# L1 attention: maxima of eight units in one instruction, a ring of two, ten of 64 units on ScalarE

**Profile.** One profiled execution on the slowest core, in us unless ns is written; L12 is line 12 of the kernel. 1 busy time (PEld: TensorE's weight loads), 2 busy tenths in 40 slices (PEclk: granted clock), 3 DMA queues, 4 the chain that ended last, 5 costly groups with the idle time before them and its releaser, 6 DMA issues. The chain is left out here.

```text
span 10048.4 us, 187067 instructions
## 1 busy us (share of the span) xinstructions
PE 8145.5 (81%) x76884; PEld 4885.9 (49%) x76884; DVE 7005.4 (70%) x10524; ACT 4663.9 (46%) x10721; POOL 5541.9 (55%) x5545
## 2 busy tenths in 40 slices
PE   4899899999999998477788888887767688888837
PEld 2666566656666665222222222223332577777732
DVE  7898888740000677678999999995454578888852
ACT  5333444444444434233677877784333333333322
POOL 0077777777777000174566666676243077777740
PEclk7999899989998999588899999997667589999966
DMA  5000100010001000100000000000100022222210
GB/s 182 22 24 25 58 27 25 26 38 23 23 23 37 31 24 4 35 2 1 3 2 2 2 2 2 2 2 1 1 1 1 13 44 45 51 45 45 46 51 9
DMA packets 275177, 251.33 MB, mean 25 GB/s; under 512 B 204433, under 2 KB 258449, under 8 KB 268628
## 3 DMA queue, kind: packets, MB, share of 16 engines
q1 hardware_dynamic: 97012, 219.26, 6.7%
q0 software_dynamic: 177312, 20.11, 3.4%
HBM read 178.16 MB, written 60.82 MB: 24 GB/s over the span
## 5 line engine op out<-in xcount | busy, mean ns | idle before, releaser
L2507 POOL DMA_INDIRECT sorted<-by_row_rows,r_pos x2112 | 2086.7, 988 | 2170.6 <-ACT e_xt L1354 1096.2
L2661 POOL DMA_INDIRECT sorted<-r_rows,r_pos x2112 | 2142.8, 1015 | 1153.2 <-issue 642.7
L2180 DVE TENSOR_TENSOR a_top<-bank,a_k 128x2048 f32<-128x2048 f32 x896 | 1972.5, 2278 | 8.5 <-ACT a_qs L2235 6.9
L2960 PE MATMUL bank<-g_parts,g_hot 128*128 128x256 bf16 x11088 | 1326.2, 286 | 250.0 <-issue 136.1
L2943 POOL DMA_INDIRECT g_g<-table,g_el x1188 | 1169.9, 985 | 362.3 <-issue 362.3
L2960 PEld LDWEIGHTS bank<-g_parts,g_hot 128*128 128x128 bf16 x11088 | 1133.0, 103 | 443.0 <-issue 144.1
L2382 PE MATMUL bank<-a_top,sc_pick_row 128*32 128x512 f32 x7168 | 953.2, 616 | 307.0 <-DVE a_top L2180 291.4
L2622 DVE TENSOR_TENSOR_SCAN r_work<-r_hit,r_base 128x528 f32<-128x528 bf16 (+4 forms) x1028 | 1072.8, 1044 | 33.6
L615 PE MATMUL bank<-f_space,f_proj 128*128 128x512 f32 x2048 | 988.3, 610 | 90.7 <-ACT f_space L752 82.5
L847 DVE TENSOR_TENSOR f_qa<-f_qa,bank 128x512 f32<-128x512 f32 x128 | 82.2, 684 | 1354.5 <-PE bank L624 1141.1
L2228 ACT ACTIVATE a_over<-a_k,a_qs 128x64 f32<-128x64 f32 x4096 | 1021.4, 337 | 0.0
(11 more groups left out here) (587 smaller groups left out, 11825.1 us busy)
## 6 DMA issues: line engine op xcount, KB each, us to landing
f_wm<-folded SPq DMA_DIRECT2D x16, 4608.0 KB
sorted<-r_rows,r_pos POOLq DMA_INDIRECT x2112
sorted<-by_row_rows,r_pos POOLq DMA_INDIRECT x2112, 2.1
g_near<-near SPq DMA_DIRECT2D x231, 128.0 KB
states<-g_st SPq DMA_DIRECT2D x33, 768.0 KB, 4.0
g_g<-table,g_el POOLq DMA_INDIRECT x1188
fp_raw<-t_modes SPq DMA_DIRECT2D x4, 2304.0 KB, 15.4
folded<-fp_turned SPq DMA_DIRECT2D x16, 576.0 KB, 9.3
```

The costliest lines, as they stand in the source:

```text
L2180: v.tensor_tensor(top[:, n % RD].rearrange("p q (h s) -> p q h s", s=S), q, kk, ALU.max).then_inc(top_done, 1)
L2507: p.indirect_dma_start(out=self.dst, out_offset=bass.IndirectOffsetOnAxis(ap=self.idx[:, k:k + 1], axis=0), in_=self.rows[:, k, :], in_off ...
L2661: p.indirect_dma_start(out=self.dst, out_offset=bass.IndirectOffsetOnAxis(ap=self.pos[:, at:at + 1], axis=0), in_=self.rows[:, part % 2, a ...
L2960: last = pe.matmul(out, hot[:, n % HB, k, j * P:(j + 1) * P], parts[:, k, s].rearrange("p f i -> p (f i)"), start=(k == 0 and s == 0), sto ...
```

**Starting point.**

| what | before |
|---|---|
| time, median of three runs | 10064.79 us |
| span of the profiled execution | 10048.4 us |
| busy over the span: TensorE, VectorE, ScalarE, GpSimd | 81%, 70%, 46%, 55% |
| from the first to the last maximum (L2180) | 4819.3 to 6842.7 us |
| busy from 5800 to 6800 us: PE, DVE, ACT, POOL | 851.73, 993.92, 798.72, 700.23 us |
| granted TensorE clock there, share of full speed | 0.99 |

**Reference program.**

```python
h = h + _L1_attn_ref(_layernorm(h, axis=-1), wqv_w, wqv_b, wk, fanin_w, fanin_b)

def one_query(qs):                      # q: [b, tok, h, w], 8 heads, 64 tokens, w = 64
    return -jnp.sum(jnp.abs(qs[:, None, :, :] - k), axis=-1) * scale
...
a = jnp.concatenate([a, jnp.zeros((b, 1, t, h), a.dtype)], axis=1)
a = jax.nn.softmax(a, axis=1)[:, :t]
bf = jnp.einsum('bsdh,bshw->bdhw', a, vf)
bb = jnp.einsum('bdsh,bshw->bdhw', a, vb)
o = (bf + bb).sum(axis=2).reshape(b, t, d)
y = o * jax.nn.sigmoid(1.702 * o)
return x + y @ fanin_w.T + fanin_b
```

**Modification.** VectorE makes the maxima of 54 units instead of 56 in a tile, in runs of eight units (six instructions of 4096 columns and one of 3072), into a ring of two slots of eight units instead of three of four. A step of TensorE waits for the whole run that holds its units, and a run waits until both steps of the run two before it are done. ScalarE makes the other ten units. The columns of a tile's queries are put in another order, so that eight units lie side by side. The order of the work on TensorE stays, the queries of the next tile after step 11 among it. GpSimd sends 22 rows a tile instead of 23, and 192 instead of 128 in the second experts.

```diff
                         divide(s, 1)
 
 
-TILE_SENDS = 23
+TILE_SENDS = 22
 FIRST_SENDS = 304
-SECOND_SENDS = 128
+SECOND_SENDS = 192
 THIRD_SENDS = 208
-ACT_SLOTS = 2
+MAX_UNITS = 54
 STEP_SENDS = 4
 
 
 def l1_attention(t, wq, wk, wvf, wvb, fan, fan_b, by_row):
 
-    nc, NH, Q4, I16, RD, GP = t.nc, 8, 4, 16, 3, 8
-    V16 = I16 - ACT_SLOTS
-    step_of = lambda n: n // V16 * I16 + n % V16
+    nc, NH, Q4, I16, RD, GP = t.nc, 8, 4, 16, 2, 8
+    UNITS = I16 * Q4
+    RUN8 = 8
+    RUNS = -(-MAX_UNITS // RUN8)
+    OVER = UNITS - MAX_UNITS
+    OVER_ENDS = (OVER - 2 * Q4, OVER - Q4, OVER)
+    OVER_SLOT = MAX_UNITS // Q4
     GROUPS = TILES // GP
     SENDS = 8
     with ExitStack() as ctx:
@@ -2093,9 +2097,9 @@
         ks = sb("k", [P, 2, NH, S])
         vf = sb("vf", [P, 2, NH, 2, D])
         vb = sb("vb", [P, 2, 2, 4, D])
-        top = sb("top", [P, RD, Q4, NH * S])
-        over = sb("over", [P, ACT_SLOTS, Q4, NH, S])
-        qs = sb("qs", [P, 2, ACT_SLOTS, NH * Q4])
+        top = sb("top", [P, RD, RUN8, NH * S])
+        over = sb("over", [P, OVER, NH, S])
+        qs = sb("qs", [P, 2, NH, OVER])
         ex = sb("ex", [P, 512])
         ln = sb("ln", [P, 512])
         a = sb("a", [P, 2, NH, S])
@@ -2120,7 +2124,7 @@
             @block.gpsimd
             def _(p):
                 for k in range(TILES):
-                    p.wait_ge(top_done, V16 * k + 1)
+                    p.wait_ge(top_done, RUNS * k + 1)
                     by_row.send_some(p, FIRST_SENDS + k * TILE_SENDS, TILE_SENDS, sent[k % SENDS])
                 for one in sent:
                     p.wait_ge(one, 16 * TILE_SENDS * TILES // SENDS)
@@ -2171,23 +2175,25 @@
                 for k in range(TILES):
                     v.wait_ge(ks_done, k + 1)
                     v.wait_ge(qs_ready, k + 1)
-                    for i in range(V16):
-                        n = k * V16 + i
+                    for j in range(RUNS):
+                        n = k * RUNS + j
+                        lo, hi = j * RUN8, min((j + 1) * RUN8, MAX_UNITS)
                         if n >= RD:
-                            v.wait_ge(sum_done, step_of(n - RD) + 1)
-                        q = q_b[k % 2][:, :].rearrange("p (h q i) -> p i q h", h=NH, q=Q4)[:, i].unsqueeze(3).broadcast_to([P, Q4, NH, S])
-                        kk = ks[:, k % 2].unsqueeze(1).broadcast_to([P, Q4, NH, S])
-                        v.tensor_tensor(top[:, n % RD].rearrange("p q (h s) -> p q h s", s=S), q, kk, ALU.max).then_inc(top_done, 1)
+                            before, run = divmod(n - RD, RUNS)
+                            v.wait_ge(sum_done, before * I16 + 2 * run + 2)
+                        q = q_b[k % 2][:, :].rearrange("p (h n) -> p n h", h=NH)[:, lo:hi].unsqueeze(3).broadcast_to([P, hi - lo, NH, S])
+                        kk = ks[:, k % 2].unsqueeze(1).broadcast_to([P, hi - lo, NH, S])
+                        v.tensor_tensor(top[:, n % RD, 0:hi - lo].rearrange("p q (h s) -> p q h s", s=S), q, kk, ALU.max).then_inc(top_done, 1)
                         g, r = k // GP, k % GP
-                        if g + 1 < GROUPS and r == 3 and i == 2:
+                        if g + 1 < GROUPS and r == 3 and j == 1:
                             centre(g + 1)
-                        if g + 1 < GROUPS and r == 3 and i == 7:
+                        if g + 1 < GROUPS and r == 3 and j == 3:
                             variance(g + 1)
-                        if g + 1 < GROUPS and r == 3 and i == 13:
+                        if g + 1 < GROUPS and r == 3 and j == RUNS - 1:
                             scaled(g + 1)
-                        if g >= 1 and r == 1 and i == 4:
+                        if g >= 1 and r == 1 and j == 2:
                             gated(g - 1)
-                        if g >= 1 and r == 1 and i == 13:
+                        if g >= 1 and r == 1 and j == RUNS - 1:
                             add(g - 1)
                 gated(GROUPS - 1)
                 add(GROUPS - 1)
@@ -2216,22 +2222,20 @@
                         last = act.activation(ks[:, k % 2, e, :], xk[:, k // GP % 2, k % GP, :], ACT.Copy, scale=wk[:, e:e + 1])
                     last.then_inc(ks_done, 1)
 
-                def over_keys(k, part):
-                    slot, q = part // Q4, part % Q4
-                    if part == 0:
+                def over_keys(k, unit):
+                    if unit == 0:
                         act.wait_ge(qs_ready, k + 1)
                         act.wait_ge(ks_done, k + 1)
-                    if q == 0 and k >= 1:
-                        act.wait_ge(sum_done, I16 * (k - 1) + V16 + slot + 1)
+                    if unit in (0,) + OVER_ENDS[:2] and k >= 1:
+                        act.wait_ge(sum_done, I16 * (k - 1) + (MAX_UNITS + unit) // Q4 + 1)
                     for e in range(NH):
-                        at_q = e * Q4 + q
-                        last = act.activation(over[:, slot, q, e, :], ks[:, k % 2, e, :], ACT.Relu, scale=-1.0, bias=qs[:, k % 2, slot, at_q:at_q + 1])
-                    if q == Q4 - 1:
+                        last = act.activation(over[:, unit, e, :], ks[:, k % 2, e, :], ACT.Relu, scale=-1.0, bias=qs[:, k % 2, e, unit:unit + 1])
+                    if unit + 1 in OVER_ENDS:
                         last.then_inc(over_done, 1)
 
                 def hold(k):
                     act.wait_ge(q_done, k + 1)
-                    held = q_b[k % 2][:, :].rearrange("p (n i) -> p i n", i=I16)[:, V16:I16, :]
+                    held = q_b[k % 2][:, :].rearrange("p (h n) -> p h n", h=NH)[:, :, MAX_UNITS:UNITS]
                     act.activation(qs[:, k % 2], held, ACT.Copy).then_inc(qs_ready, 1)
 
                 def squares(g):
@@ -2322,18 +2326,18 @@
                         root(g + 1)
                     if k >= 1:
                         move(k - 1)
-                    over_some(k, 4, 5)
+                    over_some(k, 4, 6)
                     if k < TILES:
                         backs(k)
                     if k + 1 < TILES:
                         keys(k + 1)
-                    over_some(k, 5, 6)
+                    over_some(k, 6, 7)
                     if k >= 1:
                         outs(k - 1)
-                    over_some(k, 6, 7)
+                    over_some(k, 7, 8)
                     if k + 1 < TILES:
                         hold(k + 1)
-                    over_some(k, 7, 8)
+                    over_some(k, 8, 10)
                     if g + 1 < GROUPS and 5 <= r < 7:
                         turned_in(g + 1, r - 5)
                 gate(GROUPS - 1)
@@ -2357,11 +2361,13 @@
                 def queries(k):
                     pe.wait_ge(xt_moved, k // 4 + 1)
                     if k >= 2:
-                        pe.wait_ge(top_done, V16 * (k - 1))
-                        pe.wait_ge(over_done, ACT_SLOTS * (k - 1))
+                        pe.wait_ge(top_done, RUNS * (k - 1))
+                        pe.wait_ge(over_done, len(OVER_ENDS) * (k - 1))
                     for e in range(NH):
                         for m in range(2):
-                            last = pe.matmul(q_b[k % 2][m * D:(m + 1) * D, e * S:(e + 1) * S], wq[:, e * D:(e + 1) * D], own_xt(k, m), start=True, stop=True)
+                            tokens = own_xt(k, m).rearrange("p (q i) -> p i q", q=Q4)
+                            out = q_b[k % 2][m * D:(m + 1) * D, e * S:(e + 1) * S].rearrange("p (i q) -> p i q", q=Q4)
+                            last = pe.matmul(out, wq[:, e * D:(e + 1) * D], tokens, start=True, stop=True)
                     last.then_inc(q_done, 1)
 
                 def offsets(k):
@@ -2372,13 +2378,17 @@
                     pe.matmul(sums[k % 2][:, :], xq[:, k // GP % 2, k % GP, :], wsum[:].unsqueeze(2).broadcast_to([D + 1, NH, S]), start=False, stop=False, skip_group_check=True)
 
                 def step(k, i):
-                    n = k * V16 + i
-                    if i < V16:
-                        pe.wait_ge(top_done, n + 1)
-                    else:
-                        pe.wait_ge(over_done, ACT_SLOTS * k + i - V16 + 1)
+                    run = i // 2
+                    if i <= OVER_SLOT:
+                        pe.wait_ge(top_done, k * RUNS + run + 1)
+                    if i >= OVER_SLOT:
+                        pe.wait_ge(over_done, len(OVER_ENDS) * k + i - OVER_SLOT + 1)
                     for q in range(Q4):
-                        rhs = top[:, n % RD, q, :] if i < V16 else over[:, i - V16, q].rearrange("p h s -> p (h s)")
+                        unit = i * Q4 + q
+                        if unit < MAX_UNITS:
+                            rhs = top[:, (k * RUNS + run) % RD, unit % RUN8, :]
+                        else:
+                            rhs = over[:, unit - MAX_UNITS].rearrange("p h s -> p (h s)")
                         last = pe.matmul(sums[k % 2][32 * q:32 * q + 32, :], t.pick_row[:, i, :], rhs, start=False, stop=(i == I16 - 1), skip_group_check=True)
```

(3 more changed lines are left out.)

**Outcome.** Run time went up by 1.2%.

The changed kernel takes 10177.11 us, the median of four runs (10171.53 to 10180.02), against 10066.82 us before (the median of four runs, one more than in the table above). The two medians differ by a factor of 1.0110; the ratio estimated from the runs is 1.0117, 95% interval 1.0099 to 1.0136. It is slower by 110 us, where 60 us had been forecast and 10170 us was the upper end of the range. The profiled execution took 10173.9 us, 125.5 us more than the one of before.

A forecast was written before the change was run, and what follows sets the result against it. VectorE bounded the attention before; its new boundary waits were to outweigh its saving: 31.6 - 1.5 + 2.8 - 0.4 = 32.5 us a tile, about 60 us more in all, giving 10127 us, range 10075 to 10170.

The forecast's parts named there:

- VectorE's work: Maxima of a tile on VectorE: seven runs need some 29.3 us; staying busy would save 1.5 us a tile, 97 us in all.
- The 0.52 us per 512 columns: VectorE's maxima: rate for the two units of 64 removed, about 1.07 us, beside seven instruction starts at 0.06 us each.
- The wait: Tile boundary: the run of six units, 3.26 us, cannot cover the path to the queries' copy; VectorE stands still about 2.8 us.
- The length of that path: From step 10's start to the end of ScalarE's queries copy: 5.96 us, with latencies 6.1, taken from the kernel before.
- What was hidden: VectorE's boundary wait: layer norm work after the last run fills 0.4 us a tile on average, leaving 32.5 us a tile.
- the 2.4 of the sum: VectorE's mean wait for the copy per tile: 2.8 us at the boundary less 0.4 us filled by layer norm work.
- ScalarE: ScalarE's two more units may delay the queries' copy a little in some tiles; no size given.
- the moved scatters cost nothing: Second experts: 64 more sends at 0.96 + 0.30 us are 81 us, fitting between the last send at 7043.99 and 7157.

**Why the prediction was wrong: the wait was found, one of its terms was not measured again.**

The main cause of the slowdown is a wait of VectorE at each tile boundary for ScalarE's copy of the next tile's queries: 211.3 us over the 63 boundaries, 3.70 us in a plain tile (one without layer norm work), where the kernel before spent none. Changes to the path that leads to the copy show it. Making that path 0.85 us shorter cut 54.5 us from the time between the stage's first and last maximum, 0.865 us a tile. With the queries made earlier and ScalarE's last units moved ahead, so that neither path held the tile, the time was that of the kernel before (ratio to it 1.0000, 0.9986 to 1.0014), with the wide runs, the ring of two and the ten ScalarE units still in.

Point by point:

- VectorE's work. I forecast 29.3 us for the seven runs of a tile. They took 29.36 us. This held. The 0.52 us per 512 columns that I gave for it does not make the 1.07 us of two units; 0.53 does, and the runs show it: two units more took VectorE 1.05 us a tile.
- The wait. I argued that a step now waits for a whole run of eight units, and that the last run of six units is too short to cover what stands between the run before it and the copy: step 10, the outputs, step 11, the queries. This held: VectorE waited for the copy at all 63 boundaries. With 56 units on VectorE instead of 54 the plain tile stayed at 33.03 us, against 33.07, so the saving on VectorE was spent on waiting.
- The length of that path is the step that failed. I took 6.1 us for it from the trace of the kernel before, with the queries at 1.08 us. But the diff also reorders the columns of the queries, and I carried the 1.08 us over without asking what the new read costs. TensorE now reads every sixteenth token of a row instead of neighbours, and the queries took 1.93 us. The path, without latencies, became 6.83 us instead of 5.96, and the wait 3.70 us instead of the 2.8 forecast. With the tokens read side by side and the columns scattered on the way out the wait was 2.85 us, as forecast, and the ratio to the kernel before 1.0076 (1.0054 to 1.0097) instead of 1.0117; the forecast of 10127 us is a ratio of 1.006.
- What was hidden. I forecast 32.5 us a tile on average; with the slow read undone it was (2093.6 - 26.0) / 63 = 32.82. The 0.4 us that layer norm work was to hide held: the mean wait for the copy was 157.1 / 63 = 2.49 us there, 0.36 less than in a plain tile. The other 0.3 us are small pieces: 0.1 us more of that wait than the 2.4 of the sum, 0.08 us of waits for slots of the ring, and rounding for the most part.
- ScalarE. I gave its two more units a little delay in some tiles. In the changed kernel they cost nothing that shows: with eight units instead of ten the ratio was 1.0139 (1.0116 to 1.0162), against 1.0117 (1.0099 to 1.0136). But they stand close behind. When the queries were made earlier and nothing else was moved, TensorE waited 2.48 us for ScalarE's last units ahead of step 15 at most boundaries, its clock fell, and the kernel was slower still, ratio 1.0163.
- What the sum had at nothing. From the last maximum to the stage's end the profiled execution took 9.4 us more. In the second experts I said that the moved scatters cost nothing; the sends were done 1.5 us ahead of the last addition, but the next stage began 9.83 us after it instead of 3.82. All seven traces with the moved scatters show that loss of some 6 us; no run moved the scatters alone, so their part in it is not shown. The second experts took 20 us less all the same, at a granted clock of 0.76 instead of 0.65; what set that clock was not tried. These pieces partly cancel, and that is luck.

**What to carry to other kernels.**

An engine that is busy without a gap may have other paths just below it; before you shorten its work, find the wait at each boundary that its last instructions cover, and count how much work stays behind the point from which that path starts. A wider instruction moves that point: whoever waits for a part of it now waits for all, while the work left to hide the path shrinks. And a reordering that looks like bookkeeping must be priced where the operands are read, above all on the path that the rest of the change has just uncovered.

**What the runs showed of the hardware.**

- In the trace a matmul of 64 float32 columns took a median of 222 ns when it read neighbouring elements and 289 ns when it read every sixteenth (64 bytes apart), and the 32 of a tile's queries in a row 1.08 and 1.93 us. The Trainium skill, Advanced Engine Details and Errata, section Memory Cachelines, states that reads which move to another 16-byte line of SBUF each time are slowed; the trace agrees, with these numbers.
- Writing such a matmul into every fourth column of a bank (columns 16 bytes apart) cost nothing: 222 ns and 1.08 us for the 32, as with columns side by side. The same section of the Trainium skill states that any access to PSUM that is not contiguous slows matmuls significantly; this one did not, and the measurement decides.
- With the queries made earlier and nothing else moved, TensorE's clock fell to 0.52 of full speed (about 1.2 GHz, the lower of its two levels) behind an idle time of 2.48 us ahead of step 15, and two steps took 3.64 instead of 1.92 us. In a tile of the same run with 1.76 us of idle time there it stayed at 1.00. TensorE ran slowly behind 44 of 48 such waits of 2.48 us, behind one of 14 of 1.76 us, and in the changed kernel behind none of 62 waits of 0.71 to 1.45 us. So a wait of TensorE could cost the next tile more than its own length: VectorE's wait for the slot grew from 1.04 to 4.36 us.
